# Seeding minus the row maximum into the score banks with VectorE, and ordering score products ahead of tanh sums

### What is the reference?

```python
# layer 0, convolutional softmax attention
e1, e2, asm = conv1x1 + prelu of group_norm(x)      # 64, 64, 128 channels x 4096
score = softmax(einsum('nci,ncj->nij', e1, e2), axis=2)
x = x + einsum('nij,ncj->nci', score, asm)
# layer 1, additive attention over the tokens, then a routed FFN
t = tanh(f[:, :, None, :] + g[:, None, :, :] + b1)  # 4096 x 4096 x 16 per image
e = exp(einsum('bija,a->bij', t, w2) + b2) * strictly_lower_triangle
t = t + (e / sum(e)) @ layer_norm(t)
t = t + ffn(layer_norm(t))                          # 64 experts, top 8 tokens each
```

### What was edited?

The two bf16 products and the three pieces go. Instead `NB(P)` on VectorE copies minus the row maximum, fp32 and equal on all partitions, into the two score banks before `QK(P)`, which now adds to them (`start=False`). `row` stores the negated maxima in DRAM scratch, and a new SP stage `bc` loads 512 of them, spread over 128 partitions, into one of four buffers, once a chunk. Odd pairs of chunks 2 and 3 of batch 0 use banks 0 and 1 (`pair_bank`), all others 4 and 5. The rank of `QK` goes from 4 to 1 and its assumed duration from 1.25 to 1.1; `NB` has rank 0. On GpSimd one fill of ones goes.

```diff
+NBC = 4
...
 
 def max_banks(b, m):
 
-    return (4 + 2 * (m % 2)) if b else 2 * (m % 2)
+
+    if b:
+        return 4 + 2 * (m % 2)
+    return 2 * (m % 2) if m else 4
+
+
+def pair_bank(P):
+
+
+    return 0 if 2 * PPC <= P < PER * PPC and P % 2 else 4
+
+
+def pair_before(P):
+    return max((x for x in range(max(0, P - 3), P) if pair_bank(x) == pair_bank(P)), default=None)
 
...
             cc = NCH * b + c
             for p in range(PPC):
                 P = cc * PPC + p
-                behind = [("PE", "QK", P - 1), ("ACT", "EX", P - 1)] if P else []
-                if p == 0 and c % (NCH // parts(b)) == 0:
-                    behind.append(("SP", "row", b, c * parts(b) // NCH))
-                put("PE", "QK", (P,), 1.25, behind, 4)
+                old = pair_before(P)
+                behind = [("DVE", "NB", P - 1) if P else None, ("ACT", "EX", old) if old is not None else None]
+                if p == 0:
+                    behind.append(("SP", "bc", b, c))
+                    if c == 0:
+                        behind.append(("DVE", "M", b, 0))
+                if pair_bank(P) == 0 and old is None:
+                    behind.append(("DVE", "M", b, NPAIR - 1))
+                put("DVE", "NB", (P,), 1.2, behind, 0)
+                put("PE", "QK", (P,), 1.1, [("DVE", "NB", P), ("PE", "QK", P - 1) if P else None], 1)
                 behind = [("PE", "QK", P)]
                 if P:
                     behind.append(("ACT", "EX", P - 1))
...
             a = (b, c)
             old = ((cc - 1) // NCH, (cc - 1) % NCH)
             s = c // PER
+            behind = [("SP", "row", b, c * parts(b) // NCH), ("SP", "bc") + old if cc else None]
+            if cc >= NBC:
+                behind.append(("DVE", "NB", PPC * (cc - NBC + 1) - 1))
+            put("SP", "bc", a, 0.1, behind, 0, 2.5)
             residual_load(("F3", b, c))
             put("DVE", "F1", a, 0.7, [("PE", "PV", cc * PPC + PPC - 1), ("DVE", "F3") + old if cc else None], 2)
             put("PE", "F2a", a, 0.9, [("POOL", "PS", cc * PPC + PPC - 1), ("DVE", "F3") + old if cc else None], 3, ring=ring)
-            put("DVE", "M1", (b, i), 1.5, [("PE", "M1", b, i), ("SP", "row", b, i - 1) if i else None], 3)
+            put("DVE", "M1", (b, i), 0.3, [("PE", "M1", b, i), ("SP", "row", b, i - 1) if i else None], 3)
             put("SP", "row", (b, i), 0.1, [("DVE", "M1", b, i)], 0, 2.5)
...
         PT = XP[:, SUP:TOK].rearrange("p (k e) -> p k e", e=EXP)
         ACC, DS = AD[:, 0, :], AD[:, 1, :]
-        E2P, NMR = E2N[:, 0:SUP], E2N[:, SUP:TOK].bitcast(bf16)
+        E2P = E2N[:, 0:SUP]
+        NMB = E2N[:, SUP:TOK].rearrange("p (c q) -> p c q", c=NBC)
...
                 n = NBLK // parts(b)
                 sp.wait_ge(s_wf, at["wf", ("M1", b, i)])
-                for j in range(3):
-                    for u in range(2):
-                        sp.dma_start(NMR[HALF * u + j:HALF * u + j + 1, BLK * n * i:BLK * n * i + BLK * n],
-                                     NMX[0:n, j, :]).then_inc(s_nmr, 16)
+                rows = p_dram[b][0:1, BLK * n * i:BLK * n * i + BLK * n].rearrange("o (k q) -> (o k) q", q=BLK)
+                sp.dma_start(rows, NM[0:n, :]).then_inc(s_nms, 16)
+
+            def bc(b, c):
+                cc = NCH * b + c
+                sp.wait_ge(s_nms, 16 * (piece(b, c * parts(b) // NCH) + 1))
+                if cc >= NBC:
+                    sp.wait_ge(s_nb, PPC * (cc - NBC + 1))
+                src = p_dram[b][0:1, CHUNK * c:CHUNK * c + CHUNK].to_broadcast([128, CHUNK])
+                sp.dma_start(NMB[:, cc % NBC, :], src).then_inc(s_nmr[cc % NBC], 16)
...
-                nc.scalar.activation(PROB[:, P % 2, :, :], PS[:, 4:6, :], ACT.Exp).then_inc(s_pe, 1)
+                i = pair_bank(P)
+                nc.scalar.activation(PROB[:, P % 2, :, :], PS[:, i:i + 2, :], ACT.Exp).then_inc(s_pe, 1)
...
             def QK(P):
                 cc, p = P // PPC, P % PPC
-                b, c = cc // NCH, cc % NCH
-                if p == 0:
-                    pe.wait_ge(s_nmr, 96 * (sum(parts(x) for x in range(b)) + c * parts(b) // NCH + 1))
-                if P:
-                    pe.wait_ge(s_pe, P)
+                c, i = cc % NCH, pair_bank(P)
+                pe.wait_ge(s_nb, P + 1)
                 for u in range(2):
                     h = slice(HALF * u, HALF * u + HALF)
-                    mm(PS[:, 4 + u, :], E2P[h, BLK * p:BLK * p + BLK], E1[h, CHUNK * c:CHUNK * c + CHUNK],
-                       start=True, stop=False)
-                for u in range(2):
-                    h = slice(HALF * u, HALF * u + 3)
-                    last = mm(PS[:, 4 + u, :], ONE3[h, :], NMR[h, CHUNK * c:CHUNK * c + CHUNK], start=False, stop=True)
+                    last = mm(PS[:, i + u, :], E2P[h, BLK * p:BLK * p + BLK], E1[h, CHUNK * c:CHUNK * c + CHUNK],
+                              start=False, stop=True, skip_group_check=True)
                 last.then_inc(s_qk, 1)
...
                 n = NBLK // parts(b)
-                if i:
-                    dve.wait_ge(s_nmr, 96 * (sum(parts(x) for x in range(b)) + i))
-                link(v.tensor_scalar(NM[0:n, :], y[0:n, 0:128], -1.0, None, ALU.mult))
-                for j in range(2):
-                    link(v.tensor_copy(NMX[0:n, j, :], NM[0:n, :]))
-                    link(v.tensor_tensor(NM[0:n, :], NM[0:n, :], NMX[0:n, j, :], ALU.subtract))
-                v.tensor_copy(NMX[0:n, 2, :], NM[0:n, :]).then_inc(s_wf, 1)
+                if piece(b, i):
+                    dve.wait_ge(s_nms, 16 * piece(b, i))
+                v.tensor_scalar(NM[0:n, :], y[0:n, 0:128], -1.0, None, ALU.mult).then_inc(s_wf, 1)
+
+            def NB(P):
+                cc, old = P // PPC, pair_before(P)
+                i = pair_bank(P)
+                if P % PPC == 0:
+                    dve.wait_ge(s_nmr[cc % NBC], 16 * (cc // NBC + 1))
+                if P % (NCH * PPC) == 0:
+
+                    dve.wait_ge(s_mxd, NPAIR * (P // (NCH * PPC)) + (NPAIR if P else 1))
+                if i == 0 and old is None:
+                    dve.wait_ge(s_mxd, NPAIR)
+                if old is not None:
+                    dve.wait_ge(s_pe, old + 1)
+                v.tensor_copy(PS[:, i:i + 2, :], NMB[:, cc % NBC, None, :].to_broadcast([128, 2, CHUNK])).then_inc(s_nb, 1)
```

More of the change, by code:

```diff
@@ L509, in hybrid_kernel @@
         ONES = sb("ones", [128, 128])
-        ONE3 = ctx.enter_context(nc.sbuf_tensor("ones_short", [128, 128], bf16))
-        NMX = ctx.enter_context(nc.sbuf_tensor("minus_max_pieces", [NBLK, 3, 128], bf16))
         MX = sb("row_max_parts", [128, NBLK, NCH // 2])
@@ L594, in hybrid_kernel @@
         s_m1 = sem("row_max_ready")
-        s_nmr = sem("minus_max_row_loaded")
+        s_nms = sem("minus_max_rows_saved")
+        s_nmr = [sem(f"minus_max_spread{i}") for i in range(NBC)]
+        s_nb = sem("minus_max_in_score_banks")
         s_qk = sem("conv_scores_ready")
@@ L666, in play, with piece @@
                 stages[key[0]](*key[1:])
+        def piece(b, i):
+            return sum(parts(x) for x in range(b)) + i
         def tanh_end(b, s):
@@ L781, in EC @@
                 sp.dma_start(B2A, b2all).then_inc(s_ec, 16)
-            play("SP", {"EC": EC, "la": la, "ln": ln, "X0": X0, "row": row, "sf": sf, "sa": sa, "g10": g10, "W": W})
+            play("SP", {"EC": EC, "la": la, "ln": ln, "X0": X0, "row": row, "bc": bc, "sf": sf, "sa": sa, "g10": g10, "W": W})
             for g in range(len(WG), GRP):
@@ L811, in _ @@
             pool.wait_ge(s_ones, 1)
-            pool.memset(ONE3[:, :], 1.0).then_inc(s_ones, 1)
+            pool.memset(S[:, :, :], 0.0).then_inc(s_ones, 1)
             pool.wait_ge(s_ones, 2)
-            pool.memset(S[:, :, :], 0.0).then_inc(s_ones, 1)
-            pool.wait_ge(s_ones, 3)
             def D(n, t):
@@ L866, in _ @@
             act.wait_ge(s_const, 16)
-            act.wait_ge(s_ones, 3)
+            act.wait_ge(s_ones, 2)
             def T(R, k):
@@ L922, in _ @@
             pe.wait_ge(s_const, 16)
-            pe.wait_ge(s_ones, 3)
+            pe.wait_ge(s_ones, 2)
             def TR(R, t):
@@ L929, in TR @@
                     pe.wait_ge(s_mxd, NPAIR)
+                    pe.wait_ge(s_pe, PER * PPC)
                     pe.wait_ge(s_wf, at["wf", ("L5", 0, PER - 1)])
@@ L1059, in M1_ @@
                 n = NBLK // parts(b)
-                pe.wait_ge(s_m1, sum(parts(x) for x in range(b)) + i + 1)
+                pe.wait_ge(s_m1, piece(b, i) + 1)
                 nc.tensor.transpose(y[0:n, 0:128], M1[:, n * i:n * i + n], pk("ident")).then_inc(s_ww, 1)
```

2 lines of the change are left out of this document (1 added, 1 removed).

### What did one profiled run look like?

One profiled execution on the slowest core, in us unless ns is written; L12 is line 12 of the kernel. 1 busy time (PEld: TensorE's weight loads), 2 busy tenths in 40 slices (PEclk: granted clock), 3 DMA queues, 4 the chain that ended last, 5 costly groups with the idle time before them and its releaser, 6 DMA issues.

```text
span 5988.5 us, 73106 instructions
## 1 busy us (share of the span) xinstructions
PE 5240.3 (88%) x29591; PEld 1767.8 (30%) x29591; DVE 2076.0 (35%) x3081; ACT 4913.8 (82%) x4186; POOL 2004.1 (33%) x1644
## 2 busy tenths in 40 slices
PE   6999988889999987989999987989999997666657
PEld 2333332223333333222333333222333333111113
DVE  7621255431231246442222246443231225000132
ACT  0129959999979969999958959999967969999970
POOL 1374431124454431113464441112455451111110
PEclk8999999999999999999999999999999999888977
DMA  0000000000000010000000010000000000000028
GB/s 25 6 13 4 11 29 1 1 1 4 8 18 8 11 39 8 1 1 1 11 15 8 11 43 8 1 1 1 8 18 8 11 29 26 1 0 1 6 97 279
DMA packets 35855, 115.85 MB, mean 19 GB/s; under 512 B 5120, under 2 KB 5952, under 8 KB 28416
## 3 DMA queue, kind: packets, MB, share of 16 engines
q1 hardware_dynamic: 34704, 110.78, 5.5%
q10 hardware_dynamic: 816, 0.39, 0.0%
HBM read 81.46 MB, written 29.49 MB: 19 GB/s over the span
## 4 chain that ended last, share of the span: by engine, by line
ACT 34%; PE 30%; issue 4%; DVE 3%; DMA 0%; POOL 0%; ACTq 0%; DVEq 0%; POOLq 0%
ACT tanh_slots L878 31%; PE ps L937 10%; PE ps L974 8%; PE ps L960 5%; ACT exp_scores L890 2%; PE ps L948 2%; PE ps L964 1%; ACT _tokens_second_and_probs L898 1%; PE ps L1100 1%; PE ps L1014 1%; DVE exp_scores L1182 0%; PE ps L991 0%; PE ps L1116 0%; PE ps L982 0%; PE ps L1118 0%
## 5 line engine op out<-in xcount | busy, mean ns | idle before, releaser
L878 ACT ACTIVATE tanh_slots<-query_part,key_part 128x2048 f32<-128x2048 f32 (+41 forms) x3072 | 4169.2, 1465 | 176.6 <-DVE key_part L1286 108.3
L937 PE MATMUL ps<-tanh_slots,packed 128*32 128x512 f32 (+2 forms) x18432 | 2072.4, 586 | 420.0 <-ACT tanh_slots L878 410.9
L834 POOL TENSOR_TENSOR context_and_exp_sums<-context_and_exp_sums,exp_scores 128x512 f32<-128x512 f32 (+3 forms) x544 | 632.1, 1184 | 2003.7 <-ACT exp_scores L890 1599.2
L937 PEld LDWEIGHTS ps<-tanh_slots,packed 128*32 128x32 f32 x18432 | 539.2, 113 | 1825.7 <-ACT tanh_slots L878 988.8
L847 POOL TENSOR_TENSOR conv_prob_sums<-conv_prob_sums,_tokens_second_and_probs 128x512 f32<-128x512 f32 x480 | 616.0, 1283 | 1248.0 <-ACT _tokens_second_and_probs L898 1244.2
L974 PE MATMUL ps<-_tokens_second_and_probs,asm_tokens 128*128 128x512 f32 x2048 | 1005.2, 615 | 0.9 <-DVE tmp_low L1204 0.9
L898 ACT ACTIVATE _tokens_second_and_probs<-ps 128x1024 f32<-128x1024 f32 x512 | 538.0, 1051 | 564.4 <-PE ps L964 378.3
L1338 DVE TENSOR_REDUCE row_max_parts<-ps 128x1 f32<-128x1024 f32 x512 | 608.0, 1220 | 485.2 <-PE ps L1053 473.4
L1198 DVE TENSOR_TENSOR context_and_exp_sums<-context_and_exp_sums,ps 128x512 f32<-128x512 f32 (+3 forms) x544 | 346.2, 639 | 861.1 <-PE ps L948 858.9
L849 POOL TENSOR_TENSOR conv_prob_sums<-conv_prob_sums,_tokens_second_and_probs 128x512 f32<-128x512 f32 x480 | 616.9, 1285 | 37.6
L960 PE MATMUL ps<-e_twice,e_and_minus_max 64*128 64x512 f32 x2048 | 575.6, 639 | 24.0 <-ACT _tokens_second_and_probs L898 20.6
(11 more groups left out here) (161 smaller groups left out, 2243.6 us busy)
## 6 DMA issues: line engine op xcount, KB each, us to landing
y_scratch<-residual_chunks SPq DMA_DIRECT2D x64, 256.0 KB, 2.0
tanh_slots<-in_wg SPq DMA_DIRECT2D x16, 1024.0 KB, 10.9
residual_chunks<-y_scratch SPq DMA_DIRECT2D x63, 256.0 KB, 2.7
residual_chunks<-in_x SPq DMA_DIRECT2D x32, 256.0 KB, 2.7
query_part<-in_x SPq DMA_DIRECT2D x4, 1024.0 KB, 5.0
normed_tokens_first<-in_x SPq DMA_DIRECT2D x4, 1024.0 KB, 7.1
p_scratch<-e_twice SPq DMA_DIRECT2D x4, 1024.0 KB, 6.8
query_part<-in_wg SPq DMA_DIRECT2D x4, 1024.0 KB, 8.4
```

The source lines that it names most:

```text
L834: pool.tensor_tensor(dst, dst, src, ALU.add).then_inc(s_ds, 1)
L878: nc.scalar.activation(S[:, 4 * (R % 2) + k, q:SUP], F[:, SUP * blk.s + q:SUP * blk.s + SUP], ACT.Tanh, bias=keypart(blk.b, kg, kg + 1)).t ...
L937: last = mm(PS[32 * k:32 * k + 32, t, off:CHUNK], w2k[:, g, :], S[:, 4 * (R % 2) + k, CHUNK * t + off:CHUNK * t + CHUNK], start=(g == 0), ...
```

### What were the times without the change?

| | before |
|---|---|
| median of 3 runs | 5985.52 us |
| profiled execution, its own time | 5990.28 us |
| its span | 5988.5 us |
| PE (TensorE) busy | 5240.3 us, 88% |
| ACT (ScalarE) busy | 4913.8 us, 82% |
| DVE (VectorE) busy | 2076.0 us, 35% |
| POOL (GpSimd) busy | 2004.1 us, 33% |
| mean granted TensorE clock | 0.962 |

### What did the forecast say?

ScalarE was taken to bound the row maxima, TensorE the stretches where pairs run. From 5985.5 us, 164 - 31 (bare runs) - 4 (start) - 15 (queueing) - 4 (spread) = 110 us gave about 5875 us, range 5820 to 5945.

### What happened to the run time?

Change in run time: -1.2%.

The changed kernel takes **5912.9 us** (median of 4 runs, 5907.1 to 5915.0) against 5986.6 us for the kernel before on the same chip. The ratio is 0.9876, interval [0.9859, 0.9893]: 74 us faster. The range of the prediction holds it; the predicted 5875 us is 38 us too fast.

A forecast was written before the change was run, and what follows sets the result against it.

The forecast's parts named there:

- 512 pairs x 0.32 = 164 us: TensorE, all pairs of key blocks: removing the two bf16 products frees a 0.32 us slot per pair, 164 us.
- each of the four parts: Third batch's softmax attention, 2760 to 3567 us: TensorE has the larger share, 252 of 265, 138.5 of 139, 298 of 309, 82 of 94.
- ScalarE takes over: Rival, tanh parts: ScalarE at 99%, moved pairs lengthen them by 64 us, gain falls to 40 or 50: 5940; chance 0.14.
- forecast lengths: Signs in the profile after: second halves about 390 us instead of 403, distance between batches 1355 or so instead of 1382.
- It gives no gain of its own.: Score products at rank 1 ahead of tanh sums: no gain where TensorE has no idle time; nothing counted.
- The ring: Bare pairs: score product to reader 1.18, exponential 1.02, VectorE copy 1.22 us and two hops, 3.58 us against 3.29 before.
- 51 x 0.6 = 31 us: Cost in bare runs: 51 pairs without tanh between, each losing 0.6 us of the gain, 31 us.
- 15 us: Beside tanh: queueing of context additions and copies on VectorE, a tenth of a microsecond on 300 pairs, 0 to 30 us.
- The start: Up to the first tanh: 70 pairs gain 22.4 us; VectorE close enough to bind at times costs 4 us.
- The spread of minus maximum: Six row loads replaced by store then broadcast load in series: costs 1 us a batch, 4 in all.
- VectorE's port: Rival: copies held up beside GpSimd's additions, 6090 to 6197 us at a third to half of pairs; 0.09 including another exposed copy.
- break-even: In the VectorE port rival: up to 20% of 512 pairs exposed (130 us) still level, from there slower.

The follow-up runs named there:

- run 7: Kernel before without the two bf16 products of each pair, same order of instructions, no copy in their place: 5925.1 us, ratio 0.9896.
- run 4: Kernel before with the rank of the score products 1 instead of 4, nothing else: 5983.3 us, ratio 0.9995.
- run 1: Changed kernel with the values of a pair put behind the score product of the next pair on TensorE: 5882.0 us, ratio 0.9825.
- 6: Changed kernel with the values behind the next score product and the score products back at rank 4: 5954.5 us, ratio 0.9942.
- run 8: Kernel before without the bf16 products and without a copy, planned with rank 1 and 1.1 us for the score products: 5889.2 us, ratio 0.9835.
- runs 2 and 3: Changed kernel with VectorE's copy cut to 64 of 512 columns per bank: 5883.9 us; the same with values behind the next score product: 5833.9 us.
- run 11: Changed kernel with values behind the next score product and 0.9 us instead of 1.1 assumed for a score product: 5919.6 us, ratio 0.9887.
- seeding alone: Changed kernel (VectorE's copy in place of the bf16 products) with the score products back at rank 4: 6101.5 us, ratio 1.0190.

### Why the prediction came out as it did

The sign, the range and the copy were right. The number was 38 us too low, and two terms of its sum were wrong by more than that and partly made up for each other.

- **"512 pairs x 0.32 = 164 us", "0.32 us for each pair that runs in it".** This is the step that failed most. The slot is right and counts for 187 pairs (60 us, run 7). For the 325 pairs beside tanh it gave 4 us. The rows said so: ScalarE had 263 of 265 us and 307 of 309 in the mixed parts, TensorE 252 and 298, and the text took the larger share in "each of the four parts" to be TensorE's. The rival "ScalarE takes over" had this mechanism and got 0.14. It shows in the forecast lengths, too: from the first tanh of the third batch's second half to the first tanh behind its last pairs, 402.4 us before and 398.2 after, where 390 was said, and 1372 us between two batches, where 1355 was.
- **"It gives no gain of its own."** Right alone (run 4: 4 us, within its interval), wrong in this change. Time freed on TensorE in the mixed parts is worth something only if pairs from the bare parts fill it, and that is what the new order does: 72 us with the copy, by the rank alone (run 1 against 6), and 36 us without products and copy, by rank and assumed duration (run 8 against 7). The two edits are worth more together than one by one.
- **The ring, "3.58 us" and "51 x 0.6 = 31 us".** The ring exists and measures 3.51 us, but only where the next score product stands ahead of the values. In the changed order it does not in 42 of 65 bare distances, and the bare pair took 4.17 us. The working left TensorE's own order out of the ring. It also counted 51 such pairs, in runs of three and more, where the trace has 65; and its "0.6 us of the gain is gone, and 0.3 more lost" is 0.61 us in all, 0.32 of gain and 0.29 of loss, as the sum has it. The order costs 31 us (run 1), nearly the whole of the 36 us between the predicted and the measured gain: with the values behind, the same sum would have met 5882 us with 5875, though by two errors that cancel.
- **"15 us" for copies that are late beside tanh.** Measured 17 to 18 us (the rest column, runs 2 and 3), for the copy's length alone, 1225 against 293 ns.
- **The start.** 18 us were forecast, 10 measured. Without copies it gives 23.6 (run 7), the copies' length costs 4 to 5.5 (runs 2 and 3; 4 said), and the new rank costs some 12 (runs 1 and 6). Most of the latter is given back by the end of the first 16 blocks: the first tanh behind them starts 24.2 us earlier than before in run 1 and 26.7 in run 6.
- **The spread of minus maximum.** The tanh parts between two batches are unchanged within 2 us, so nothing of it is seen. The broadcast load lands in 3.3 us.
- **VectorE's port.** By the trace, 499 of the 512 copies lie for over 80% of their time beside a GpSimd instruction; they average 1225 ns, and the 7 with none beside them 1216. The reductions out of PSUM take 1220. What the prediction drew from the Trainium skill, page "SBUF — State Buffer", section "Who interferes with whom", agrees with these numbers. The rival is out. Its break-even was off, too: 20% of the pairs at 1.26 us are 129 us, more than the 110 of the gain; level is 17%.

The 77 us by the trace's own sums: the start gives 10.2. 52 pairs leave the bare runs, where a gap was 3.61 us on average, 188 us, and the 65 left cost 0.55 more each, 36. The 52 add 1.03 us of ScalarE each beside tanh, 54, and the rest lengthens by another 31, of which 17 go with the copy's length; what the other 14 are stays open. 10 + 188 - 36 - 54 - 31 = 77. Two parts of the change were not tried apart: the use of banks 0 and 1 by 16 pairs, and, with the copy in place, the assumed duration of 1.1 us.

### What carries over to other kernels?

In a stretch where two engines are both nearly full, a cut on one of them can be worth next to nothing by itself (here 4 us of 104); count it only where the other has room, and then ask whether the order can bring in work from elsewhere. When a new wait enters a ring, read what the waiting engine has in its queue behind and ahead of it: here one rule in the plan was worth as much as 0.9 us of a copy. After a change of an assumed duration, look at the whole order, not only at the stage that it is for (run 11). And try the parts of a change apart and together: seeding alone lost 114 us, the rank alone gave nothing, both gave 74, and with the values behind 105.
